# Second layer's attention heads: order of the hi/lo splits on ScalarE and VectorE, and place of the unsplit probability block

### What is the reference?

```python
def _L1_attn_ref(x, W_K, W_Q, W_V, W_O):          # x: (8, 512, 256), layer-normed
    k = jnp.einsum('ihd,bpd->biph', W_K, x)       # 16 heads of 128
    q = jnp.einsum('ihd,bpd->biph', W_Q, x)
    v = jnp.einsum('ihd,bpd->biph', W_V, x)
    scores = jnp.einsum('biph,biqh->biqp', k, q)
    mask = jnp.tril(jnp.ones((pos, pos), dtype=x.dtype))
    masked = scores * mask - jnp.float32(10000000000.0) * (1.0 - mask)
    attn = jax.nn.softmax(masked / jnp.sqrt(jnp.float32(d_head)), axis=-1)
    z = jnp.einsum('biqp,biph->biqh', attn, v)
    z_flat = jnp.transpose(z, (0, 2, 1, 3)).reshape(b, pos, -1)
    return jnp.einsum('df,bqf->bqd', W_O, z_flat)
```

### What does the change do?

The three queues of a head are reordered; no arithmetic is added or left out. On ScalarE the high parts of the probabilities now follow q's and stand before k's; the high part of the out weights goes behind v's. On VectorE the low parts of the probabilities likewise go between q's and k's. The unsplit last key tile moves from bank 3 (beside tile 1) to bank 4 (beside tile 2), its copy is made ahead of the third bank's high part, and TensorE's unsplit product with it becomes the last of z instead of the third of four.

```diff
-        PROB_TILES = ((0,), (1, 3), (2,))
+        PROB_TILES = ((0,), (1,), (2, 3))
         def prob_at(j):
-            return ((0, 0), (1, 0), (2, 0), (1, 3 * P))[j]
+            return ((0, 0), (1, 0), (2, 0), (2, 2 * P))[j]
 # ScalarE: high_qk(g) becomes high_q(g) and high_k(g)
             def high_probs(g):
                 for n in range(3):
                     sc.wait_ge(s_t, 3 * g + n + 1)
-                    if LAST in PROB_TILES[n]:
-                        sc.activation(p_last[:], bank[2 + n][:, LAST * P:T], ACT.Copy)
+                    if n == 2:
+                        sc.activation(p_last[:], bank[4][:, 2 * P:3 * P], ACT.Copy)
                     high(p2[0][:, n, 0:PROB_COLS[n]], bank[2 + n][:, 0:PROB_COLS[n]], s_ph)
                 softmax(g)
                 if g + 1 < NG:
-                    high_qk(g + 1)
-                    high_out_weights(g + 1)
+                    high_q(g + 1)
+                high_probs(g)
+                if g + 1 < NG:
+                    high_k(g + 1)
                 if b > 0 and H_UNIT < h <= H_UNIT + NM:
                     high_unit(b - 1, h - H_UNIT - 1)
-                high_probs(g)
                 if g + 2 < NG:
                     high_v(g + 2, bank[5][:])
+                if g + 1 < NG:
+                    high_out_weights(g + 1)
+                if g + 2 < NG:
                     high_qk_weights(g + 2)
 # VectorE: low_qk(g) becomes low_q(g) and low_k(g)
                 if g + 1 < NG:
-                    low_qk(g + 1)
+                    low_q(g + 1)
+                low_probs(g)
+                if g + 1 < NG:
+                    low_k(g + 1)
                 if b > 0 and H_UNIT < h <= H_UNIT + NM:
                     ffn_low(b - 1, h - H_UNIT - 1)
-                low_probs(g)
                 invert_sums(g)
 # TensorE
             def make_z(g):
-                for n, tiles in enumerate(PROB_TILES):
+                for n, t_ in ((0, 0), (1, 1), (2, 2), (2, LAST)):
                     pe.wait_ge(s_pl, 3 * g + n + 1)
-                    for t_ in tiles:
...
```

More of the change, by code:

```diff
@@ L816, in layer_norm_high, with high_q @@
                     high(dst[0][:, k, :], bank[bank0 + k][:], s_hTa[n])
-            def high_qk(g):
+            def high_q(g):
                 sc.wait_ge(s_q, g + 1)
@@ L821, in high_qk, with high_k @@
                 high(q2[0][:, P:T], bank[0][:, P:T], s_qh, SCALE)
+            def high_k(g):
                 sc.wait_ge(s_k, g + 1 + 2 * START)
@@ L942, in _ @@
             layer_norm_high(2, 0, h2[0], 6)
-            high_qk(0)
+            high_q(0)
+            high_k(0)
             high_v(0, bank[5][:])
@@ L1312, in _, with low_q, low_k @@
             unpack_to(NB * LUTN)
-            def low_qk(g):
+            def low_q(g):
                 v.wait_ge(s_qh, g + 1)
                 low(q2, bank[0][:, P:T], s_ql, lambda part: part[:, P:T], scale=SCALE)
+            def low_k(g):
                 v.wait_ge(s_kh, g + 1)
@@ L1499, in _ @@
             layer_norm_low(2, 0, h2[0], 6)
-            low_qk(0)
+            low_q(0)
+            low_k(0)
             low_v(0, bank[5][:])
@@ L1840, in make_z @@
                 done = 0
-                for n, tiles in enumerate(PROB_TILES):
+                for n, t_ in ((0, 0), (1, 1), (2, 2), (2, LAST)):
                     pe.wait_ge(s_pl, 3 * g + n + 1)
-                    for t_ in tiles:
[L1844 to L1851, removed]
+                    n_, c = prob_at(t_)
+                    done += 1
+                    if t_ == LAST:
+                        ins = mm(bank[0][:, t_ * P:T], v_last[g // 2 % 2][:, g % 2, :], p_last[:],
+                                 start=done == 1, stop=done == NT)
+                        continue
+                    ins = mm3(bank[0][:, t_ * P:T], parts(v2[g // 2 % 2], lambda t: t[:, t_, g % 2, :]),
+                              parts(p2, lambda t: t[:, n_, c:c + T - t_ * P]), done == 1, done == NT)
                 ins.then_inc(s_z, 1)
```

### What does the profiler show before the change?

The page is one execution under the profiler, slowest core; times in us unless marked ns, Lnnn a source line. Parts: engine busy times, 40 slices in busy tenths (PEclk is TensorE's granted clock), DMA queues, the critical chain, the costliest instruction groups (busy, mean ns, idle before and its releaser), DMA issues. The chain is left out here.

```text
span 2277.7 us, 37727 instructions
## 1 busy us (share of the span) xinstructions
PE 2166.3 (95%) x13096; PEld 1880.3 (83%) x13096; DVE 1691.5 (74%) x4363; ACT 1380.1 (61%) x3553; POOL 543.6 (24%) x516
## 2 busy tenths in 40 slices
PE   6799999888999999999999999999999999999995
PEld 4676767666788999889989988998998898899884
DVE  6888888787876777876866777677687778767663
ACT  3543434114655766785686678578668767857861
POOL 0211323411113423222321322222232132212210
PEclk9899999989999999999999999999999999999998
DMA  8001000226641112111211211211121121111100
GB/s 288 1 1 40 35 26 31 77 114 192 195 139 44 61 45 72 56 42 61 66 42 38 89 43 38 80 52 38 60 71 50 39 75 56 42 47 54 41 1 19
DMA packets 88540, 145.83 MB, mean 64 GB/s; under 512 B 8352, under 2 KB 55840, under 8 KB 88352
## 3 DMA queue, kind: packets, MB, share of 16 engines
q1 hardware_dynamic: 67104, 111.94, 15.0%
q0 software_dynamic: 6144, 16.79, 2.1%
q10 hardware_dynamic: 15104, 14.68, 1.9%
HBM read 105.63 MB, written 37.75 MB: 63 GB/s over the span
## 5 line engine op out<-in xcount | busy, mean ns | idle before, releaser
L882 ACT ACTIVATE pr<-bank,negmax 128x128 f32<-128x128 f32 (+3 forms) x512 | 263.5, 527 | 141.7 <-DVE negmax L1378 141.7
L567 POOL TENSOR_TENSOR wo_low<-wraw_o,wo_high 128x256 fp32r<-128x256 f32 x128 | 95.4, 745 | 841.5 <-ACT wo_high L612 841.5
L557 POOL TENSOR_TENSOR wqk_low<-wraw,wqk_high 128x512 fp32r<-128x512 f32 x128 | 165.1, 1290 | 322.1 <-ACT wqk_high L612 322.1
L1378 DVE CUSTOM_DVE_ANT_0 bank<-bank,causal 128x128 f32<-128x128 f32 (+3 forms) x512 | 234.7, 520 | 1.1 <-PE bank L1530 1.1
L1405 DVE SCALAR_TENSOR_TENSOR xs<-bank,rinv,xs 128x256 f32<-128x256 f32 x512 | 211.6, 474 | 1.2 <-PE bank L1530 1.2
L1528 PE MATMUL bank<-h_high,wqk_high 128*128 128x512 f32 x512 | 202.4, 395 | 2.2 <-DVE h_low L992 2.2
L1529 PE MATMUL bank<-h_low,wqk_high 128*128 128x512 f32 x512 | 202.9, 396 | 0.0
L992 DVE TENSOR_TENSOR z_low<-bank,z_high 128x512 fp32r<-128x512 f32 x128 | 88.5, 692 | 153.6 <-ACT z_high L612 153.6
L1530 PE MATMUL bank<-h_high,wqk_low 128*128 128x512 f32 x512 | 202.0, 395 | 0.0
L992 DVE TENSOR_TENSOR p_low<-bank,p_high 128x512 fp32r<-128x512 f32 (+2 forms) x384 | 189.6, 547 | 9.1 <-ACT p_high L612 1.0
L612 ACT ACTIVATE p_high<-bank 128x512 fp32r<-128x512 f32 (+2 forms) x384 | 177.2, 508 | 0.7 <-PE bank L1835 0.7
(11 more groups left out here) (295 smaller groups left out, 6515.4 us busy)
## 6 DMA issues: line engine op xcount, KB each, us to landing
wraw<-in_wpair SPq DMA_DIRECT2D x64, 512.0 KB, 4.1
wraw<-in_wpair SPq DMA_DIRECT2D x64, 256.0 KB, 4.4
wraw_o<-in_wpair SPq DMA_DIRECT2D x64, 256.0 KB, 2.5
tokens_by_expert<-zero SPq DMA_DIRECT2D x10, 1024.0 KB, 10.5
xt<-tokens_by_expert SPq DMA_DIRECT2D x40, 256.0 KB, 3.2
expert_results<-ey ACTq DMA_DIRECT2D x40, 256.0 KB, 3.6
wres<-in_wexp SPq DMA_DIRECT2D x1, 6144.0 KB, 19.7
xs<-x_between_stages SPq DMA_DIRECT2D x8, 512.0 KB, 4.5
```

What stands on the lines that cost most here:

```text
L557: pool.tensor_tensor(low, wraw[r][:, 2 * e * D:2 * (e + 1) * D], high.bitcast(F32), ALU.subtract).then_inc(s_wq, 1)
L567: pool.tensor_tensor(wo2[e][1][:], wraw_o[r][:, e, :], wo2[e][0][:].bitcast(F32), ALU.subtract).then_inc(s_wo, 1)
L882: ins = sc.activation(pr[:, i, 0:(i + 1) * P], score(i), ACT.Exp, scale=-1.0, bias=negmax[:, i:i + 1], accum_out=rsum[:, i:i + 1])
L1378: ins = v.tensor_tensor_reduce(score(i), score(i), causal[:, (NT - 1 - i) * P:NT * P], -1.0, -NEG, ALU.add, ALU.min, negmax[:, i:i + 1])
```

### How long did it take before?

| what | value |
|---|---|
| median of 3 runs | 2287.2 us (2284.66 to 2289.64) |
| profiled execution, its own time | 2279.41 us |
| profiled execution, span | 2277.7 us |
| mean granted TensorE clock | 0.983 |
| PE busy | 2166.3 us, 95% of the span, 13096 matmuls |
| DVE busy | 1691.5 us, 74% |
| ACT busy | 1380.1 us, 61% |
| POOL busy | 543.6 us, 24% |

### What did the forecast say?

TensorE was taken as the bound where the change acts: 11 us from the wait ahead of z, 0 to 2 us for the unsplit block, less 1 to 2 us for late VectorE, gave 2277 us against 2287, between 2270 and 2284.

### What happened to the run time?

New time over old: 0.9983, so close to no change.

Over 20 runs each, the changed kernel took 2278.86 us (2277.04 to 2285.55) and the kernel before 2283.8 us (2278.56 to 2289.64). The ratio is 0.9983, with a 95% interval of 0.9976 to 0.9990: about 3.9 us faster (2.3 to 5.5). The two medians lie 4.9 us apart; the text goes by the ratio, which has an interval. The forecast was 10 us.

The account below looks back on a forecast made before the run.

Parts of the forecast that it names:

- The wait ahead of z: First matmul of z in plain heads waits for k's low part on VectorE; 0.18 us each, some 62 heads, 11 us.
- 1 to 2 us for heads whose VectorE is late: Taken off the forecast gain on TensorE: 1 to 2 us for heads in which VectorE is late.
- The strongest way to no gain: Plain heads: ScalarE idles until first transposes, queue slips some 0.4 us; out projection 0.2 us later would leave 2287 us.
- The unsplit block: End of z: moving it there puts two float32 pairs side by side, given 0 to 2 us; matmul columns unchanged.

### Why the direction was right and the size was not

**The wait ahead of z was real and the change removed it.** The forecast said that in plain heads the first product of z stands idle behind k's low part on VectorE and that about 0.18 us a head would come back, 11 us in 62 heads. Plain are here the heads without feed-forward products, without a layer norm and without two weight splits in a row on ScalarE. Measured: 52 of them fell from 10.54 to 10.38 us each, 8.4 us together. 0.18 was read from two start distances in one head; 0.16 is what the whole head gave. The count was read from a mean, in which other heads looked like waiting ones: in 14 heads (5 of the later sequences, 12 of all but the last) the first product of z keeps a record of 0.47 us or more after the change, right behind the transposes of a layer norm.

**The step that failed is the deduction of "1 to 2 us for heads whose VectorE is late".** It should have been about 5.5 us, in 18 heads, and through ScalarE. Four odd heads of the first sequence lost 0.30 us each instead of gaining, head 5 of the seven later sequences 0.19 us and head 11 0.42 us: 1.2 + 1.3 + 2.9 us. That, against 8.4 us, is the main cause of the small gain: 3.25 us over all the heads in the profiled executions, 3.9 us (2.3 to 5.5) in the timed runs.

**The mechanism of the loss is a queue that slips.** Before, ScalarE began k's split 0.19 us after the transposes started, while TensorE was still transposing. After, the next thing in its queue is a probability bank that is only ready 0.63 us in, so it idles 1.18 us instead of 0.75 with ready work right behind. In a plain head it catches up before z is done. In the 18 heads that lost, with two weight splits in a row, a layer norm's splits or the last SiLU of the feed-forward block in that queue, it does not: in head 11 z's high part started 6.92 us into the head instead of 6.49, and the out projection waited 0.81 us for z's low part instead of 0.41. The Trainium skill, in "TensorE: Matmul & The Clock Gate", section "Architectural detail: the array is 16× 32×32, not 1× 128×128", states that ScalarE and VectorE work through their queues as strict first-in first-out; this trace agrees, with the 1.18 us of waiting in front of work that was ready. A SiLU alone does not make the loss: heads 6 to 10 of the later sequences have one too, but more feed-forward products on TensorE, and changed by no more than 0.04 us each.

**Two runs show it from both ends.** With the out weights' high part (0.42 us) put into the idle stretch, the kernel took 2274.62 us, ratio 0.9969 (0.9951 to 0.9988), and the heads summed to 8.0 us less than before. With the weight splits put behind z's high part instead, and the idle stretch left as it was, it took 2274.01 us, ratio 0.9962 (0.9948 to 0.9976), 8.8 us less. By the head times, either end of the queue gives back about 5 of the 5.5 us; the timed intervals alone, against 0.9976 to 0.9990 for the whole change, would not settle it for the first of the two.

**The strongest way to no gain was the right mechanism in the wrong heads.** The forecast named ScalarE idling until the first transposes and a queue that slips by some 0.4 us, but priced it for the plain heads, which have room for it. The heads that lost have none: in head 11 z's high part already followed the v weights' without a gap in the trace before, and the out projection already waited 0.41 us. That could be read there.

**The unsplit block was worth nothing.** The forecast gave its move 0 to 2 us. With the block back in its old place and only the new order kept, the kernel took 2278.92 us, ratio 0.9977 (0.9966 to 0.9988), against 0.9983 (0.9976 to 0.9990) with the block moved as well, and the same heads lost the same time, so the block is not what held z back either.

**The absolute time came nearer than the difference.** The 2287.2 us from which the forecast subtracted is a median of three runs; over twenty the kernel before takes 2283.8 us. That 2278.86 us lies so near the forecast 2277 is luck: the base was 3.4 us too high and the gain about 6 us too large, and the two errors offset each other. The difference is the number to judge by: 10 us forecast, 3.9 measured.

### What carries over to other kernels?

When an operation is moved ahead in an in-order queue, ask when its input is ready: if that is later than the input of what stood there, the whole queue slips, and the place to price it is the iteration in which that queue has the least room before the next engine waits for it, not the typical one. Put work whose input has long been there (here a weight split) into the hole, or behind the operation that the next engine waits for; each brought the gain from 3.9 us to 7 or 9. Compare iteration by iteration where an untouched stage varies more than the effect.

### What did the runs show of the hardware that was not expected?

A cost can stand in the record of one matmul in one order and in the start of another in the next. With the unsplit float32 pair ahead of it, the first 256-column product of the third probability tile has a mean of 365 ns, and 287 ns with the pair moved behind. TensorE's groups by shape, 830 to 2250 us, of the run with only the order changed, and then of the whole change:

```profile
L1540 PE MATMUL bank<-p_high,v_high 128*128 128x256 f32 x117 | 42.7, 365 | 0.0
```

```profile
L1540 PE MATMUL bank<-p_high,v_high 128*128 128x256 f32 x117 | 33.6, 287 | 0.0
```

Read as a saving, that would be 78 ns in each of 128 heads, 10 us; yet plain heads take 10.366 us with the long record and 10.382 with the short one. The starts show where the 78 ns went. One head with only the order changed, then one of the whole change:

```profile
2056.63 0.38 PE L1859 MATMUL bank<-p_last,v_last 128*128 128x128 f32 x2
2056.77 0.36 PE L1540 MATMUL bank<-p_high,v_high 128*128 128x256 f32 x1
2056.97 0.28 PE L1541 MATMUL bank<-p_low,v_high 128*128 128x256 f32 x1
```

```profile
750.98 0.28 PE L1540 MATMUL bank<-p_high,v_high 128*128 128x256 f32 x1
...
751.33 0.39 PE L1858 MATMUL bank<-p_last,v_last 128*128 128x128 f32 x2
...
751.55 0.39 PE L1834 MATMUL bank<-k_first,q_first 128*128 128x128 f32 x2
```

With the pair ahead, the product behind it starts after 0.14 us and the one after that 0.20 us later; over the 52 plain heads the second distance is 0.20 us, and 0.13 us with the pair moved. The pair moved behind, the next pair starts 0.22 us after it instead of the 0.14 us above. So the 0.08 us moved and was not saved. The Trainium skill, in "Perfetto Trace Analysis", section "Tensor Engine Instruction (MATMUL, LD_WEIGHTS)", states that the end of such a record is estimated rather than observed. Here the starts bear out the longer record; that nothing was saved shows only in the distances between starts, summed over a whole head.
